# Attention scores in fixed halves of the array's rows, interleaved, with the outer stack loaded twice

## What was changed

Each stack is 48 rows, with its two extra rows right behind it, at row 0 or at row 64. Scores use rows 0 to 47 for A and B0 and rows 64 to 111 for B1; shifted scores use rows 0 to 49 for B0 and rows 64 to 113 for A and B1. A is therefore loaded at both bases. One DMA brings query and key rows of a run of parts (3 per copy instead of 6). The two kinds of scores alternate by query tile, and the stacks are no longer cleared at the start.

```diff
--- before.py
+++ after.py
@@ -50,7 +50,10 @@
 
 VW, VSTEP, ODD = 32, 36, 16
 HEAD_ORDER = [half + 2 * g + odd for half in (0, HALF) for odd in range(2) for g in range(4)]
-SHIFT = 126
+STACK = 48
+SCORE_ROWS = {"A": 0, "B0": 0, "B1": 64}
+SHIFTED_ROWS = {"A": 64, "B0": 0, "B1": 64}
+STACK_LOADS = {"A": 6, "B0": 3, "B1": 3}
 
 RUNS = ((0, 1), (1, 2), (3, 3))
 
@@ -150,6 +153,16 @@
     return PLACE[(kind, k + off)] // 3 if known(k) else k + off + {"A": -2, "B0": 1, "B1": 1}[kind]
 
 
+def loads_done(kind, k, off, own):
+
+    if known(k):
+        n = PLACE[(kind, k + off)]
+        return sum(STACK_LOADS[INSTANCES[m][0]] for m in range(n % 3, n + own, 3))
+    if kind == "A":
+        return 6 * (turn3(kind, k, off) + own)
+    return 3 * (turn3(kind, k, off) + own) + 3
+
+
 def before(kind, k, off):
 
     if not known(k):
@@ -218,8 +231,9 @@
         BQ, BK, BV, G1, B1, G2, B2, RW = 0, 2, 4, 6, 7, 8, 9, 10
 
 
-        qs = [sb(f"qs{i}", [128, H, T], BF16) for i in range(3)]
-        ks = [sb(f"ks{i}", [128, H, T], BF16) for i in range(3)]
+        qks = [sb(f"qks{i}", [128, 2, H, T], BF16) for i in range(3)]
+        qs = [both_of[:, 0] for both_of in qks]
+        ks = [both_of[:, 1] for both_of in qks]
         vext = [sb(f"vext{i}", [128, QT * H * VSTEP]) for i in range(3)]
         probs = sb("probs", [128, H, QT * T])
         qk = sb("qk", [128, 2 * T])
@@ -270,7 +284,6 @@
         wp_a_in = sem("wp_a_in")
         x_in = [sem(f"x_in{i}") for i in range(3)]
         passed = {e: sem(f"passed_{e}") for e in ("dve", "pool", "sp")}
-        zeroed = sem("zeroed")
         ones_in = sem("ones_in")
         pool_const = sem("pool_const")
         xn = sem("xn")
@@ -383,20 +396,23 @@
 
             def ones_rows(i):
 
-                sp.dma_start(ks[i][SHIFT:SHIFT + 2, :, :], onerow[:, :].rearrange("p (h n) -> p h n", h=H)).then_inc(ones_in, 16)
+                for base in (0, 64):
+                    sp.dma_start(ks[i][base + STACK:base + STACK + 2, :, :],
+                                 onerow[:, :].rearrange("p (h n) -> p h n", h=H)).then_inc(ones_in, 16)
 
             def shift_rows(k, kind, off, half):
 
                 i = place(kind, k, off)
                 wait(sp, shift_out, 2 * i + half + 1)
-                sp.dma_start(qs[ring3(kind, k, off)][SHIFT:SHIFT + 2, half * HALF:(half + 1) * HALF, :],
+                top = SHIFTED_ROWS[kind] + STACK
+                sp.dma_start(qs[ring3(kind, k, off)][top:top + 2, half * HALF:(half + 1) * HALF, :],
                              shiftrow[:, half, :]).then_inc(shift_in[half], 16)
 
             def store_parts(k, kind, off):
                 i, r = place(kind, k, off), ring3(kind, k, off)
                 wait(sp, split, 3 * i + 3)
                 alone(sp, passed["sp"])
-                wait(sp, stacked[r], 96 * turn3(kind, k, off))
+                wait(sp, stacked[r], 16 * loads_done(kind, k, off, 0))
                 sp.dma_start(scratch[r].rearrange("c d h n -> (d h) c n"), parts[r][:, :, :]).then_inc(parts_out[r], 16)
 
             def stack_heads(k, kind, off):
@@ -404,10 +420,12 @@
                 wait(sp, parts_out[r], 16 * (turn3(kind, k, off) + 1))
                 alone(sp, passed["sp"])
                 wait(sp, e_ready, 16 * (i - 2))
-                for c, n in RUNS:
-                    for dst, first in ((qs, 0), (ks, 6 - n)):
-                        sp.dma_start(dst[r][KD * c:KD * (c + n), :, :],
-                                     scratch[r, first:first + n].rearrange("c d h n -> (c d) h n")).then_inc(stacked[r], 16)
+                for base in sorted({SCORE_ROWS[kind], SHIFTED_ROWS[kind]}):
+                    for c, n in RUNS:
+                        start = scratch[r]
+                        two = bass.AP(start.tensor, start.offset, [[H * T, KD * n], [(6 - n) * KD * H * T, 2], [1, H * T]])
+                        sp.dma_start(qks[r][base + KD * c:base + KD * (c + n), :, :, :].rearrange("p j h n -> p j (h n)"),
+                                     two).then_inc(stacked[r], 16)
 
             def step(k):
                 for slot in SLOTS:
@@ -442,10 +460,8 @@
 
             for b in range(2):
                 store_parts(0, "A", b)
-                sp.wait_ge(zeroed, 2 * b + 2)
                 stack_heads(0, "A", b)
             sp.wait_ge(onerow_set, 1)
-            sp.wait_ge(zeroed, 6)
             for i in range(3):
                 ones_rows(i)
             shift_rows(0, "A", 0, 0)
@@ -710,25 +726,27 @@
                             last = pe.matmul(o[:, e], ct[e][:, q * 128:(q + 1) * 128], wo[:, e, :], start=False, stop=(e == NM - 1))
                     last.then_inc(mix_ps, 1)
 
-            def scores(k, kind, off, h):
-                i, r = place(kind, k, off), ring3(kind, k, off)
-                if h == 0:
-                    pe.wait_ge(stacked[r], 96 * (turn3(kind, k, off) + 1))
-                wait(pe, s_max, 16 * i + h - 1)
-                for q in range(QT):
-                    last = pe.matmul(s_ps[h % 2][:, q * T:(q + 1) * T], qs[r][0:SHIFT, h, q * 128:(q + 1) * 128],
-                                     ks[r][0:SHIFT, h, :], start=True, stop=True)
-                last.then_inc(s_ready, 1)
-
-            def shifted_scores(k, kind, off, h):
-                i, r = place(kind, k, off), ring3(kind, k, off)
-                if h % HALF == 0:
-                    pe.wait_ge(shift_in[h // HALF], 16 * (i + 1))
-                wait(pe, e_done, 16 * i + h - 1)
-                for q in range(QT):
-                    last = pe.matmul(e_ps[h % 2][:, q * T:(q + 1) * T], ks[r][:, h, q * 128:(q + 1) * 128],
-                                     qs[r][:, h, :], start=True, stop=True)
-                last.then_inc(e_ready, 1)
+            def scores(k, kind, off, h, q):
+                i, r, base = place(kind, k, off), ring3(kind, k, off), SCORE_ROWS[kind]
+                if q == 0:
+                    if h == 0:
+                        pe.wait_ge(stacked[r], 16 * loads_done(kind, k, off, 1))
+                    wait(pe, s_max, 16 * i + h - 1)
+                last = pe.matmul(s_ps[h % 2][:, q * T:(q + 1) * T], qs[r][base:base + STACK, h, q * 128:(q + 1) * 128],
+                                 ks[r][base:base + STACK, h, :], start=True, stop=True)
+                if q == QT - 1:
+                    last.then_inc(s_ready, 1)
+
+            def shifted_scores(k, kind, off, h, q):
+                i, r, base = place(kind, k, off), ring3(kind, k, off), SHIFTED_ROWS[kind]
+                if q == 0:
+                    if h % HALF == 0:
+                        pe.wait_ge(shift_in[h // HALF], 16 * (i + 1))
+                    wait(pe, e_done, 16 * i + h - 1)
+                last = pe.matmul(e_ps[h % 2][:, q * T:(q + 1) * T], ks[r][base:base + STACK + 2, h, q * 128:(q + 1) * 128],
+                                 qs[r][base:base + STACK + 2, h, :], start=True, stop=True)
+                if q == QT - 1:
+                    last.then_inc(e_ready, 1)
 
             def probs_v(k, kind, off, quad, q):
 
@@ -758,10 +776,11 @@
 
             def run_slot(k, name, attend, maxima, last):
                 for h in heads_of(attend, maxima, last):
-                    if attend and real(k, attend[1]):
-                        shifted_scores(k, *attend, h)
-                    if maxima and real(k, maxima[1]):
-                        scores(k, *maxima, h)
+                    for q in range(QT):
+                        if attend and real(k, attend[1]):
+                            shifted_scores(k, *attend, h, q)
+                        if maxima and real(k, maxima[1]):
+                            scores(k, *maxima, h, q)
                     if h in (1, 3) and last and real(k, last[1]):
                         probs_v(k, *last, 3, h // 2)
                     if h % 2 and h >= 5 and attend and real(k, attend[1]):
@@ -773,10 +792,8 @@
             for slot in START:
                 if slot[0] == "turn to B":
                     pe.wait_ge(row3_in, 16 * 3)
-                if slot[0] == "maxima A0":
-                    pe.wait_ge(zeroed, 6)
                 if slot[0] == "attend A0":
-                    pe.wait_ge(ones_in, 16 * 3)
+                    pe.wait_ge(ones_in, 16 * 6)
                     pe.wait_ge(const_in, 16 * 7)
                 run_slot(0, *slot)
             run_steps(pe, step)
@@ -1288,21 +1305,12 @@
                             what(k, *args)
 
 
-            def clear(stack):
-                dve.memset(stack[:, :, :].bitcast(U32), 0).then_inc(zeroed, 1)
-
             for b in range(3):
-                if b == 0:
-                    clear(qs[b])
-                norm_x(0, b, 0)
-                norm_x(0, b, 1)
-                if b > 0:
-                    clear(qs[b])
-                norm_x(0, b, 2)
+                for part in range(3):
+                    norm_x(0, b, part)
                 if b == 1:
                     for n in range(3):
```

(1 more changed line is left out.)

## The computation

```python
def _L0_attn_ref(x, Wq, Wk, Wv):                  # A
    q = (x @ Wq.T).reshape(B, S, H, Hd)           # H = 16, Hd = 8
    k = (x @ Wk.T).reshape(B, S, H, Hd)
    v = (x @ Wv.T).reshape(B, S, H, Hd)
    energy = jnp.einsum('bqhd,bkhd->bhqk', q, k)
    attn = jax.nn.softmax(energy / jnp.sqrt(jnp.float32(D)), axis=-1)
    out = jnp.einsum('bhqk,bkhd->bqhd', attn, v).reshape(B, S, D)
...
q = jnp.einsum('btd,mdhk->mbhtk', n1, mha_wq) + mha_bq[:, None, :, None, :]     # m = 0: B0, m = 1: B1
kk = jnp.einsum('btd,mdhk->mbhtk', n1, mha_wk) + mha_bk[:, None, :, None, :]
scores = jnp.einsum('mbhtk,mbhsk->mbhts', q, kk) / jnp.sqrt(jnp.float32(KD))
attn = jax.nn.softmax(scores, axis=-1)
ctx = jnp.einsum('mbhts,mbhsk->mbthk', attn, v)
```

## Where the time went without the edit

| what | before |
|---|---|
| median of 3 runs | 944.82 us |
| profiled execution: its time, its span | 943.48 us, 941.5 us |
| PE busy | 854.9 us, 91% |
| PE weight loads | 506.5 us, 54% |
| DVE busy | 721.6 us, 77% |
| ACT busy | 633.5 us, 67% |
| granted PE clock, mean | 0.986 |
| DMA, share of 16 engines | 36.2%, 64.52 MB |
| chain that ended last | PE 67%, DMA 14%, DVE 6%, issue 6% |

### Profiler output for the unedited kernel

The page is one execution under the profiler, slowest core; times in us unless marked ns, Lnnn a source line. Parts: engine busy times, 40 slices in busy tenths (PEclk is TensorE's granted clock), DMA queues, the critical chain, the costliest instruction groups (busy, mean ns, idle before and its releaser), DMA issues.

```text
span 941.5 us, 25099 instructions
## 1 busy us (share of the span) xinstructions
PE 854.9 (91%) x7652; PEld 506.5 (54%) x7652; DVE 721.6 (77%) x1865; ACT 633.5 (67%) x1384; POOL 263.9 (28%) x412
## 2 busy tenths in 40 slices
PE   3687599999999999999999999999999997878995
PEld 2343255555555556555556555555555553534885
DVE  7684688878888878888887878787978785753666
ACT  2167277777778777777777777777777765647652
POOL 5102423232324232323233333323222122100233
PEclk9999799999999999999999999999999999989999
DMA  5423543534253433434343342534344223220011
GB/s 151 89 36 110 110 76 74 81 69 83 53 90 62 86 66 78 75 68 83 69 73 79 68 85 51 92 58 77 63 83 73 53 53 68 51 36 3 12 39 40
DMA packets 56533, 65.17 MB, mean 69 GB/s; under 512 B 5723, under 2 KB 50396, under 8 KB 51868
## 3 DMA queue, kind: packets, MB, share of 16 engines
q1 hardware_dynamic: 56482, 64.52, 36.2%
HBM read 42.69 MB, written 20.97 MB: 68 GB/s over the span
## 4 chain that ended last, share of the span: by engine, by line
PE 67%; DMA 14%; DVE 6%; issue 6%; ACT 3%; POOL 2%; DVEq 1%; SPq 1%; POOLq 0%; ACTq 0%
PE e_ps L729 18%; PE o_ps L747 18%; PE s_ps L719 15%; DMA qs<-shiftrow 10%; PE miscX L645 3%; PE miscY L670 3%; DMA ks<-part_scratch 3%; PE miscX L710 2%; DVE rowmax L1060 2%; PE miscY L657 2%; PE miscY L676 2%; PE miscX L701 1%; ACT probs L846 1%; DMA part_scratch<-parts 1%; PE o_ps L803 1%
## 5 line engine op out<-in xcount | busy, mean ns | idle before, releaser
L1060 DVE TENSOR_REDUCE rowmax<-s_ps 128x2 f32<-128x512 f32 x768 | 515.0, 685 | 155.9 <-PE s_ps L719 149.9
L846 ACT ACTIVATE probs<-e_ps 128x512 f32<-128x512 f32 x768 | 445.2, 597 | 193.6 <-PE e_ps L729 188.5
L719 PE MATMUL s_ps<-ks,qs 126*128 126x256 bf16 x1536 | 301.2, 278 | 31.8 <-DMA ks<-part_scratch 23.8
L729 PE MATMUL e_ps<-qs,ks 128*128 128x256 bf16 x1536 | 298.6, 276 | 15.2 <-DMA qs<-shiftrow 10.6
L747 PE MATMUL o_ps<-probs,vext 128*32 128x256 f32 x3072 | 246.1, 392 | 0.1
L729 PEld LDWEIGHTS e_ps<-qs,ks 128*128 128x128 bf16 x1536 | 118.4, 98 | 156.6 <-ACT probs L846 83.3
L719 PEld LDWEIGHTS s_ps<-ks,qs 126*128 126x128 bf16 x1536 | 148.7, 99 | 65.3 <-DVE rowmax L1060 20.8
L747 PEld LDWEIGHTS o_ps<-probs,vext 128*32 128x32 f32 x3072 | 60.6, 108 | 82.1 <-issue 77.1
L355 POOL TENSOR_TENSOR rest<-qk,parts 128x512 f32<-128x512 f32 x46 | 54.0, 1175 | 135.7 <-ACT parts L879 135.7
L363 POOL TENSOR_TENSOR parts<-rest,parts 128x512 bf16<-128x512 f32 x46 | 53.3, 1159 | 3.7
L531 POOL TENSOR_SCALAR var_epsa<-mva 128x2 f32<-128x2 f32 x16 | 3.5, 220 | 152.2 <-DVE mva L1111 152.2
(11 more groups left out here) (127 smaller groups left out, 860.3 us busy)
## 6 DMA issues: line engine op xcount, KB each, us to landing
part_scratch<-parts SPq DMA_DIRECT2D x48, 384.0 KB, 2.6
qs<-part_scratch SPq DMA_DIRECT2D x48, 192.0 KB
ks<-part_scratch SPq DMA_DIRECT2D x48, 192.0 KB
qs<-part_scratch SPq DMA_DIRECT2D x48, 128.0 KB
ks<-part_scratch SPq DMA_DIRECT2D x48, 128.0 KB
qs<-part_scratch SPq DMA_DIRECT2D x48, 64.0 KB
ks<-part_scratch SPq DMA_DIRECT2D x48, 64.0 KB
out<-result SPq DMA_DIRECT2D x16, 128.0 KB, 1.8
```

What stands on the lines that cost most here:

```text
L719: last = pe.matmul(s_ps[h % 2][:, q * T:(q + 1) * T], qs[r][0:SHIFT, h, q * 128:(q + 1) * 128], ks[r][0:SHIFT, h, :], start=True, stop=True)
L729: last = pe.matmul(e_ps[h % 2][:, q * T:(q + 1) * T], ks[r][:, h, q * 128:(q + 1) * 128], qs[r][:, h, :], start=True, stop=True)
L846: act.activation(probs[:, h, :], e_ps[h % 2][:, :], ACT.Exp).then_inc(e_done, 1)
L1060: dve.tensor_reduce(rowmax[:, h // HALF, :, h % HALF:h % HALF + 1], s_ps[h % 2][:, :].rearrange("p (q n) -> p q n", q=QT), AX_X, ALU.max). ...
```

## Timing with the edit

New time over old: 1.208, so slower.

| | before | after |
|---|---|---|
| median | 944.81 us (942.15 to 946.71) | 1140.51 us (1136.61 to 1146.05) |
| ratio | | 1.208, 95% interval 1.201 to 1.214 |
| span of the profiled execution | 941.5 us | 1134.6 us |
| PE busy; mean granted PE clock | 854.9 us; 0.986 | 881.1 us; 0.843 |
| share of "DMA" on the chain that ended last | 14% | 35% |

The change made the kernel 21% slower, against a forecast of 4% faster. The other engines do the work they did before: DVE is busy 711.1 us (721.6 before), ACT 635.2 us (633.5). What is new is time in which PE stands still (span less busy time, 253.5 us in place of 86.6), and time in which PE runs at half its clock.

A forecast was written before the change was run, and what follows sets the result against it. The prediction took PE to set the pace, with DVE's 13.5 us limiting the gain: 945 us, less 91 for overlapping row halves, plus 55 for late shift rows, about 908 us, 8 times in 10 between 870 and 940.

The forecast's parts named there:

- PE sets the pace around the change, PE work follows PE work without a break: In a slot of 16 heads PE is busy nearly throughout, DVE 13.5 us and ACT 12.4 of 16.3 us.
- The two row halves may run side by side, up to 0.22 us per head: Shifted scores and scores in opposite row halves may overlap as column tiles do, saving up to 3.5 us per slot.
- So a slot falls from 16.3 to about 14.4 us, -91 us over 48 slots: In each slot of 16 heads, DVE's 13.5 us lets only part of the 3.5 us overlap saving through.
- one number from around the value matmuls: Longer PE restart after each change of mode, 0.33 against 0.22 us, counted inside the 14.4 us slot estimate.
- The shift rows land near 518 and head 8 waits 4 to 5 us, 13 times, +55 us: Shift rows for heads 8 to 15 queue behind two copies of A, in one slot of three; wanted about 513.4.
- The supposed better spread of merged loads: In the DMA queue, merged loads spread better, so shift rows behind two copies land near 518 instead of 514.
- The strongest way to end slower: the halves don't overlap and both kinds hold each other up, 965 us: Score matmuls: no overlap, DVE's and ACT's releases coupled within a head, late shift rows remain; chance of slower overall 0.12.
- The dropped clearing saves 3 us, which the double first load eats: At the kernel's start, no clearing of stacks saves 3 us, cancelled by loading A twice first.

## Afterwards

### Why the prediction was wrong

The forecast was 908 us (870 to 940) and the kernel took 1140.51.

**The main cause.** Two things of like size act together. First, the score matmuls use 48 or 50 of the array's rows in place of 126 and 128 that were mostly zeros, and TensorE then works for long stretches at its lower clock of 1.2 GHz. The kernel before with only its scores narrowed to 48 and 50 rows took 1086.6 us median (1054.8 to 1131.95) against 946.1, with a granted clock of 0.855 to 0.911 against 0.98. Second, the shift rows, which PE waits for, come late behind the second copy of A. The changed kernel with that copy issued one place later in the queue took 1050.6 us: of the 195 us lost, 90 are the place of the copy. With A loaded once and used at row 0 the kernel took 1022.7 us, and 77 us were still lost.

How the 193 us between the two profiled spans divide can be estimated. PE stands still for 253.5 us in place of 86.6, which is +167 us; 154.5 of them are waits for shift rows, in before 10.6. PE is busy at half clock for some 265 us, in before 14 (busy time and granted clock in stretches of 4 us). Three slots of the narrowed kernel took 90.5 us at half clock (186.4 to 276.8 us) and 51.0 at full clock, so 44% of such time is loss: some +110 us. The rest, some -84 us, is less PE work, which fits halves that run side by side. With A's second copy issued later the same three terms are +76, +111 and -85 us: what the better place brought back is idle time, and the clock's share stayed.

That the rows hold the clock down in the changed kernel too is inferred from the run that narrowed them alone. Opposite halves also leave PE idle more often, and that this adds to the clock's share is not excluded; by itself it is not the cause, as the clock was down with all stacks at row 0.

**"PE sets the pace around the change, PE work follows PE work without a break": half right for before.** PE was busy 48.1 of 48.8 us in three slots. But the chain of waits has a break about once in three slots: a DMA of shift rows of 5.16 us from 492.95 us, and 10% of the whole chain is such transfers. They were nearly as long as PE's work already, so a faster PE met them at once: with A loaded once they are 17% of the chain, in the changed kernel 31%.

**"The two row halves may run side by side, up to 0.22 us per head": right.** After the change a shifted score and a score start in the same hundredth of a microsecond (511.60), and a head's four matmuls are issued within 0.12 us in place of 0.44. The Trainium skill, TensorE: Matmul & The Clock Gate, Part 3 on packing small matmuls, states starts some 4 ns apart for matmuls of 32 rows in distinct row groups; the trace, with halves of 64 rows, agrees to its hundredth of a microsecond. Putting B0's and B1's stacks in opposite halves, with A loaded once and kept at row 0, gave 1022.7 us, against 1140.0 (1101.55 to 1249.27) with all stacks at row 0.

**"So a slot falls from 16.3 to about 14.4 us, -91 us over 48 slots": this step failed, even at full clock.** In the kernel with A loaded once, at a granted clock of 1.00 and without long stalls, the two overlapped slots take 15.9 and 16.4 us, in before 15.6 and 16.8, and three slots 49.6 us, in before 48.0 to 49.8. Three things stand where the gain should be; how much each took was not measured apart. DVE is busy 13.3 to 14.9 us of such a slot and has its own chain; shift rows behind a single copy take 6.2 us from issue to landing and stand on the chain for that long; and each change between matmuls over all rows and over half of them costs a pause. The last was put inside the estimate of 14.4 us with one number from around the value matmuls, where it was there before. It is new at every small matmul: with only the rows narrowed, three slots at full clock took 51.0 us in place of 48.0 to 49.8.

**"The shift rows land near 518 and head 8 waits 4 to 5 us, 13 times, +55 us": right mechanism, too small a term.** They landed at 523.8 after 14.36 us, and PE waited 8.94 us; in the next three cycles the longest wait was 8.47, 7.75 and 8.00 us. Over the kernel PE waited 154.5 us for shift rows in place of 10.6, which is 144 us for a term put at 55. The supposed better spread of merged loads didn't show: with merged loads and A loaded once the shift rows took 5.2 to 6.2 us, before 5.0 to 5.6. Moving A's second copy behind the shift rows brought 14.36 down to 7.18 us and the kernel from 1140.5 to 1050.6 us. (The three numbers of the sum, 945 - 91 + 55, give 909 and not 908.)

**What the sum lacked: the clock.** The prediction took every duration from rows at full clock. The mean granted clock of before was 0.986, and even so it held the warning: near 100 us, around a wait for a stack, it fell to 0.50, and was back at 1.00 only by 120 us. Narrowed to 48 rows, the same kernel lost the clock after the same wait and had it at 0.50 until about 290 us, with PE busy 50.00 us in each 50 us from 150 to 250. Later it lost the clock again, near 863 us, though PE had been busy 9.65 of 10 us and had waited no longer than 0.62 us; before kept 1.00 from 125 to 780 us through waits of up to 1.2 us. The Trainium skill, TensorE: Matmul & The Clock Gate, Part 1, says that "the default state is throttled, and activity releases the throttle". By the profile's busy share the clock should then have risen between 150 and 250 us; it did not, so the measurement decides: a busy PE in the profile is not enough to bring the clock back.

**"The strongest way to end slower: the halves don't overlap and both kinds hold each other up, 965 us": wrong rival.** The halves overlap, and the alternation by query tile alone, over all rows, took 954.1 us against 946.1 (ratio 1.0096, 1.0066 to 1.0127), clock 0.98. It is a real cost of 8 to 9 us and not the cause.

**"The dropped clearing saves 3 us, which the double first load eats": the load ate more.** With A loaded once the first scores began at 27.7 us, before at 29.3, and with A loaded twice at 36.0.

**What stays open.** Why the clock stays down on 48 rows was not taken apart further. It is not known either why it stays down for so different times (in the narrowed kernel some 10 us near 810 and 175 us from 115), and the granted clock does not sort the executions by time: of those on 48 rows the longest has the highest. The record misses some falls: with all stacks at row 0 and A loaded once it says 1.00 from 200 to 250 us, while eight value matmuls take 1.08 us, as at half clock, and not 0.64. No run had opposite halves at full clock throughout, so what they would bring then is known only from stretches (49.6 us for three slots). The merged loads were not run alone.

### What to carry to other kernels

Zero rows in a matmul can be worth keeping. Before narrowing matmuls to a part of the array, look in the profile for lulls of PE after which the clock has to come back, and measure the narrowing by itself, as the clock fell here without a lull of 1 us too: a version that changes nothing but the number of rows costs one run and here would have told of more than 100 us. And before adding bytes to a DMA queue, find the small transfer behind them that something waits for: 8 KB of shift rows behind 1.5 MB cost 90 us, which came back with the same bytes in another order.

When PE gets faster, ask what fills the slot next. Here DVE was busy 13.5 of 16.3 us and the shift rows were already landing barely in time, so little of the 3.5 us per slot that opposite halves could save was able to arrive.

### What the runs showed of the hardware

- With matmuls over 48 and 50 rows for the scores, the granted clock stayed at 0.50 (1.2 GHz) from about 115 to 290 us, with PE busy throughout from 150 us on; with 126 and 128 rows and otherwise the same kernel it was back at 1.00 by 120 us, some 25 us after it had first fallen. On 48 rows it also fell near 863 us with no wait of PE above 0.62 us before it. In the kernel with all stacks at row 0 and A loaded twice, it was 0.57 from 600 to 650 us with PE busy throughout, and executions took 1472.0 and 1526.32 us.
- Times on 48 rows spread: four executions of the kernel on 48 rows ranged over 77 us, seven of before over 4.4 us.
- Matmuls in opposite halves of the rows start together (511.60 and 511.60), and with the stacks in one half they start 0.11 us apart.
- The same transfer of 8 KB took from 2.85 to 14.36 us: 2.85 us where no stack had been handed over for 10 us, 4.6 to 7.2 us behind one copy of a stack, and 14.36 us behind two copies of A.
- The recorded granted clock can be wrong: from 200 to 250 us of the kernel with all stacks at row 0 and A loaded once it is 1.00, while value matmuls take 1.08 us for eight, as at 0.50, and 253 matmul instructions pass in 50 us, where 446 pass from 300 to 350 us.
